# Attention scores from two float32r parts in two row groups of TensorE, with three-bank activations

**Trace summary.** One profiled execution on the slowest core, in us unless ns is written; L12 is line 12 of the kernel. 1 busy time (PEld: TensorE's weight loads), 2 busy tenths in 40 slices (PEclk: granted clock), 3 DMA queues, 4 the chain that ended last, 5 costly groups with the idle time before them and its releaser, 6 DMA issues.

```text
span 864.4 us, 14355 instructions
## 1 busy us (share of the span) xinstructions
PE 768.9 (89%) x4890; PEld 331.0 (38%) x4891; DVE 215.1 (25%) x550; ACT 615.7 (71%) x817; POOL 196.4 (23%) x197
## 2 busy tenths in 40 slices
PE   4599993968999999999999999999999996789980
PEld 3488882422222222222222222222222234688870
DVE  7644444881000000000000000000000017644433
ACT  2143333347999999999999999999999973234332
POOL 4277773460000000000000000000000001477772
PEclk9699996988999999999999999999999997799995
DMA  9511113033000000100000100000000001011114
GB/s 282 205 43 48 47 49 119 31 100 99 25 5 29 29 1 29 30 1 28 28 1 27 28 8 20 28 21 7 28 0 0 1 1 50 24 45 44 49 47 149
DMA packets 24838, 38.96 MB, mean 45 GB/s; under 512 B 4870, under 2 KB 18938, under 8 KB 24291
## 3 DMA queue, kind: packets, MB, share of 16 engines
q1 hardware_dynamic: 19266, 26.62, 9.9%
q0 software_dynamic: 4672, 9.06, 3.6%
q10 hardware_dynamic: 864, 2.82, 0.9%
HBM read 27.69 MB, written 11.21 MB: 45 GB/s over the span
## 4 chain that ended last, share of the span: by engine, by line
PE 68%; issue 9%; POOL 8%; DVE 7%; DMA 5%; ACT 1%; SPq 1%; POOLq 0%; DVEq 0%; ACTq 0%
PE PS L1111 30%; PE PS L1095 29%; POOL xg L678 4%; PE PS L561 3%; DMA xg<-xn_dram,idx 2%; POOL y_dram L683 2%; PE PS L570 2%; DMA shared<-y_dram 1%; PE PS L412 1%; POOL shared L940 1%; DVE X L736 1%; DMA X<-in_L_attn_x 1%; DMA y_dram<-yt,idx 1%; PE PS L553 1%; PE PS L424 1%
## 5 line engine op out<-in xcount | busy, mean ns | idle before, releaser
L1152 ACT ACTIVATE shared<-PS 128x1024 f32<-128x1024 f32 x512 | 495.0, 1022 | 14.0 <-PE PS L1095 6.4
L1111 PE MATMUL PS<-shared,vslot 128*32 128x512 f32 x2048 | 272.3, 604 | 0.7
L1095 PE MATMUL PS<-qslot,kslot 96*128 96x512 bf16 x1024 | 265.6, 382 | 1.5 <-ACT shared L1152 0.9
L1095 PEld LDWEIGHTS PS<-qslot,kslot 96*128 96x128 bf16 x1024 | 79.1, 98 | 276.2 <-ACT shared L1152 210.5
L1176 DVE STREAM_TRANSPOSE Oq<-PS 128x512 f32<-128x512 f32 x16 | 11.5, 717 | 486.0 <-PE PS L1111 486.0
L398 POOL TENSOR_SCALAR XN<-X,mv,rstd 128x128 f32<-128x128 f32 x9 | 7.5, 843 | 536.3 <-DVE rstd L387 536.3
L561 PE MATMUL PS<-xgT,wcur 128*128 128x128 f32 x864 | 112.7, 280 | 5.6 <-DVE wcur L656 2.2
L561 PEld LDWEIGHTS PS<-xgT,wcur 128*128 128x128 f32 x864 | 101.9, 191 | 14.4 <-issue 11.6
L678 POOL DMA_INDIRECT xg<-xn_dram,idx x74 | 73.4, 992 | 60.9 <-DVE idx L481 38.9
L1111 PEld LDWEIGHTS PS<-shared,vslot 128*32 128x32 f32 x2048 | 40.5, 108 | 110.4 <-ACT shared L1152 106.8
L683 POOL DMA_INDIRECT y_dram<-yt,idx x72 | 75.1, 1043 | 31.7 <-issue 18.9
(11 more groups left out here) (146 smaller groups left out, 324.1 us busy)
## 6 DMA issues: line engine op xcount, KB each, us to landing
kslot<-k_dram SPq DMA_DIRECT2D x15, 288.0 KB
qslot<-q_dram SPq DMA_DIRECT2D x15, 288.0 KB
shared<-y_dram SPq DMA_DIRECT2D x16, 256.0 KB, 6.0
xn_dram<-XN SPq DMA_DIRECT2D x2, 1024.0 KB, 6.0
Wgu<-in_L_ffn_Wg SPq DMA_DIRECT2D x1, 1584.0 KB, 9.9
Wgu<-in_L_ffn_Wu SPq DMA_DIRECT2D x1, 1584.0 KB, 14.2
k_dram<-wcur SPq DMA_DIRECT2D x4, 384.0 KB, 2.9
q_dram<-wcur SPq DMA_DIRECT2D x12, 128.0 KB, 2.3
```

Of the source, the lines that this page charges most:

```text
L1095: last = nc.tensor.matmul(PS[:, 2 * (g % GB) + k, :], kslot[0:KR, r, kt * P:(kt + 1) * P], qslot[0:KR, r, (2 * half + k) * CH:(2 * half + ...
L1111: last = nc.tensor.matmul(PS[32 * q:32 * q + 32, 6, :], vslot[:, r, kt, :], EXP[:, v % SLOTS, q * CH:(q + 1) * CH], start=(kt == 0), stop= ...
L1152: nc.scalar.activation(EXP[:, v % SLOTS, half * 2 * CH:(half + 1) * 2 * CH].rearrange("p (b n) -> p b n", b=2), PS[:, b:b + 2, :], ACT.Exp ...
```

**Timings so far.**

- time, median of 3 runs: 865.69 us (864.18 to 868.24)
- span of the profiled execution: 864.4 us, its only time on record
- TensorE products busy: 768.9 us (89%)
- ScalarE busy: 615.7 us (71%)
- score products, 1024: 265.6 us
- value products, 2048 records: 272.3 us
- exponentials, 512: 495.0 us
- chain that ended last: PE 68%, of it 30% value products and 29% score products

**Computes.**

```python
b, s, d_model = x.shape          # 1, 2048, 128
h = NUM_HEAD                     # 16
hd = d_model // h                # 8
scale = jnp.sqrt(jnp.float32(h + D_KV + D_Q))
query = qt_c + qt_r              # (b, h, s, hd), float32
key = kt_c + kt_r
attn = jnp.einsum('bhqd,bhkd->bhqk', query, key) / scale
attn = jax.nn.softmax(attn, axis=-1)
out = jnp.einsum('bhqk,bhkd->bhqd', attn, value)
```

**Change tried.** Query and key are split into two float32r parts; four products of parts make 32 rows, and with 2 shift rows a score product contracts 34 array rows. Query chunks of even number lie in array rows 0 to 63 and those of odd number in rows 64 to 127, and the keys stand in both groups. Scores are counted in units of 512 columns, 64 a head. ScalarE takes three units (1536 columns, three banks) with one activation, 21 such and one of a single unit a head; two sets of three banks alternate, and the value products of successive heads use banks 6 and 7 in turn. The ring of exponentials holds 12 units as before. Two head slots stand in place of three. The preparation stage makes two parts, not three.

```diff
-PARTS = 3
+PARTS = 2
 ROWS = PARTS * PARTS * HD
-KR = 96
-SLOTS = 3
-GB = 3
+KR = ROWS + PARTS
+RG = 2
+GROUP = P // RG
+HALF = T // RG
+SLOTS = 2
+TAKE = 3
+HEAD_UNITS = NT * NC
+HEAD_TAKES = -(-HEAD_UNITS // TAKE)
+RING_TAKES = 4
...
-        qslot = sb("qslot", [P, SLOTS, T], BF16)
-        kslot = sb("kslot", [P, SLOTS, T], BF16)
+        qslot = sb("qslot", [P, SLOTS, HALF], F32)
+        kslot = sb("kslot", [P, SLOTS, T], F32)
...
-                nc.scalar.copy(parts[:, u % 2, 0, :], temp[:, FULL, u % 2, :]).then_inc(part0, 1)
+                nc.scalar.copy(parts[:, u % 2, 0, :].bitcast(F32R), temp[:, FULL, u % 2, :]).then_inc(part0, 1)
...
-                nc.scalar.copy(parts[:, u % 2, 1, :], temp[:, REST, u % 2, :]).then_inc(part1, 1)
...
-                nc.vector.tensor_tensor(parts[:, u % 2, 2, :], temp[:, REST, u % 2, :], parts[:, u % 2, 1, :], ALU.subtract).then_inc(part2, 1)
...
-                nc.gpsimd.tensor_tensor(temp[:, REST, b, :], temp[:, FULL, b, :], parts[:, b, 0, :], ALU.subtract).then_inc(rest1, 1)
+                nc.gpsimd.tensor_tensor(parts[:, b, 1, :], temp[:, FULL, b, :], parts[:, b, 0, :], ALU.subtract).then_inc(rest1, 1)
...
+            for g in range(RG):
+                sp.dma_start(kslot[g * GROUP:g * GROUP + ROWS, r, cols],
+                             k.to_broadcast([PARTS, HD * PARTS, cols.stop - cols.start])).then_inc(done, 16)
...
-                if not (fixed and G < GB):
-                    pe.wait_ge(exped, G - GB + 1)
-                for k in range(2):
-                    last = nc.tensor.matmul(PS[:, 2 * (g % GB) + k, :], kslot[0:KR, r, kt * P:(kt + 1) * P],
-                                            qslot[0:KR, r, (2 * half + k) * CH:(2 * half + k + 1) * CH], start=True, stop=True)
+                if not (fixed and n == 0 and t < 2):
+
+                    pe.wait_ge(exped, n * (SLOTS * HEAD_TAKES) + (t - 1))
+                for j, unit in enumerate(take_units(th)):
+                    kt, c_ = unit // NC, unit % NC
+                    rows = slice(c_ % RG * GROUP, c_ % RG * GROUP + KR)
+                    last = nc.tensor.matmul(PS[:, TAKE * (t % 2) + j, :], kslot[rows, r, kt * P:(kt + 1) * P].bitcast(F32R),
+                                            qslot[rows, r, c_ // RG * CH:(c_ // RG + 1) * CH].bitcast(F32R), start=True, stop=True)
                 last.then_inc(score, 1)
...
-                    last = nc.tensor.matmul(PS[32 * q:32 * q + 32, 6, :], vslot[:, r, kt, :], EXP[:, v % SLOTS, q * CH:(q + 1) * CH],
+                    t, j = divmod(kt * NC + c_, TAKE)
+                    u = (r * HEAD_TAKES + t) % RING_TAKES * TAKE + j
+                    last = nc.tensor.matmul(PS[32 * c_:32 * c_ + 32, V_BANK + r, :], vslot[:, r, kt, :], EXP[:, u, :],
                                             start=(kt == 0), stop=(kt == NT - 1))
...
+                for t in range(SLOTS * HEAD_TAKES):
+                    if ahead_too or t + 2 < SLOTS * HEAD_TAKES:
+                        scores(n, t + 2)
+                    else:
+                        pe.wait_ge(exped, n * (SLOTS * HEAD_TAKES) + (t + 1))
+                    while v < SLOTS * NT and last_take(v) == t:
+                        values(n, v)
+                        v += 1
...
-                    nc.scalar.activation(EXP[:, v % SLOTS, half * 2 * CH:(half + 1) * 2 * CH].rearrange("p (b n) -> p b n", b=2),
-                                         PS[:, b:b + 2, :], ACT.Exp, scale=SCORE_SCALE).then_inc(exped, 1)
+                nc.scalar.activation(EXP[:, u:u + m, :], PS[:, b:b + m, :], ACT.Exp, scale=SCORE_SCALE).then_inc(exped, 1)
```

More of the change, by code:

```diff
@@ L28 @@
 F32 = mybir.dt.float32
+F32R = mybir.dt.float32r
 F16 = mybir.dt.float16
@@ L236, in macaron_block @@
         snext = sb("snext", [P, 2, P], F32)
-        sparts = sb("sparts", [P, PARTS, 2, P], BF16)
-        zeros48 = sb("zeros48", [PARTS * H, P], BF16)
+        sparts = sb("sparts", [P, PARTS, 2, P], F32)
+        zeros32 = sb("zeros32", [PARTS * H, P], F32)
         Oq = sb("Oq", [P, CH], F32)
@@ L246, in macaron_block @@
         xn_dram = [dram(f"xn_dram{f}", [T, D], F32) for f in range(2)]
-        k_dram = dram("k_dram", [P, PARTS, T], BF16)
-        q_dram = dram("q_dram", [H, PARTS, HD, T], BF16)
-        shift_dram = dram("shift_dram", [PARTS, H, T], BF16)
+        k_dram = dram("k_dram", [P, PARTS, T], F32)
+        q_dram = dram("q_dram", [H, RG, PARTS, HD, HALF], F32)
+        shift_dram = dram("shift_dram", [PARTS, H, T], F32)
         y_dram = [dram(f"y_dram{f}", [K2 * T, D], F32) for f in range(2)]
@@ L771, in macaron_block @@
         UNITS = 2 * NC
-        T1, T2, FULL, REST = range(4)
+        T1, T2, FULL = range(3)
         def fold_tensor(pe):
@@ L953, in load_k, with load_q @@
             k = k_dram[rows, :, cols].rearrange("d j n -> (d j) n").unsqueeze(0)
-            sp.dma_start(kslot[0:ROWS, r, cols], k.to_broadcast([PARTS, HD * PARTS, cols.stop - cols.start])).then_inc(done, 16)
-        def load_q(sp, h, r, cols, done):
+            for g in range(RG):
+                sp.dma_start(kslot[g * GROUP:g * GROUP + ROWS, r, cols],
+                             k.to_broadcast([PARTS, HD * PARTS, cols.stop - cols.start])).then_inc(done, 16)
+        def load_q(sp, h, r, cols, groups, done):
             head = slice(h, h + 1) if isinstance(h, int) else bass.ds(h, 1)
-            q = q_dram[head, :, :, cols].rearrange("h i d n -> (h i d) n").unsqueeze(1)
-            sp.dma_start(qslot[0:ROWS, r, cols], q.to_broadcast([PARTS * HD, PARTS, cols.stop - cols.start])).then_inc(done, 16)
+            for g in range(groups):
+                q = q_dram[head, g, :, :, cols].rearrange("h i d n -> (h i d) n").unsqueeze(1)
+                sp.dma_start(qslot[g * GROUP:g * GROUP + ROWS, r, cols],
+                             q.to_broadcast([PARTS * HD, PARTS, cols.stop - cols.start])).then_inc(done, 16)
         def load_shift(sp, h, r, done):
             src = shift_dram[:, h, :] if isinstance(h, int) else shift_dram[:, bass.ds(h, 1), :].rearrange("a h n -> a (h n)")
-            sp.dma_start(qslot[SHIFT_ROW:SHIFT_ROW + PARTS, r, :], src).then_inc(done, 16)
-        HEAD_DMAS = 2
+            src = src.rearrange("a (c g n) -> a g c n", g=RG, n=CH)
+            for g in range(RG):
+                at = g * GROUP + SHIFT_ROW
+                sp.dma_start(qslot[at:at + PARTS, r, :].rearrange("a (c n) -> a c n", n=CH), src[:, g]).then_inc(done, 16)
+        HEAD_DMAS = 2 * RG
         def unbounded(engine_type, eng, ready):
@@ L998, in maxima_tensor @@
                     pe.wait_ge(m_max, h * NT + i if i >= 1 else h * NT + 1)
+                    c_ = i // (CH // P)
+                    rows = slice(c_ % RG * GROUP, c_ % RG * GROUP + KR)
+                    at = c_ // RG * CH + i % (CH // P) * P
                     for k in range(NC):
-                        last = nc.tensor.matmul(PS[:, 4 * (i % 2) + k, :], qslot[0:KR, MAX_SLOT, i * P:(i + 1) * P],
-                                                kslot[0:KR, MAX_SLOT, k * CH:(k + 1) * CH], start=True, stop=True)
+                        last = nc.tensor.matmul(PS[:, 4 * (i % 2) + k, :], qslot[rows, MAX_SLOT, at:at + P].bitcast(F32R),
+                                                kslot[rows, MAX_SLOT, k * CH:(k + 1) * CH].bitcast(F32R), start=True, stop=True)
                     last.then_inc(m_score, 1)
@@ L1026, in attention_sync @@
             early, tail = slice(0, (NC - 1) * CH), slice((NC - 1) * CH, T)
[L1027 to L1031, removed]
+            sp.wait_ge(pads, 6)
             sp.dma_start(shift_dram.rearrange("a h (i n) -> (a h) i n", n=P),
-                         zeros48[:, :].unsqueeze(1).to_broadcast([PARTS * H, NT, P])).then_inc(const_rows, 16)
+                         zeros32[:, :].unsqueeze(1).to_broadcast([PARTS * H, NT, P])).then_inc(const_rows, 16)
             for u in range(UNITS):
                 c_, b = u // 2, u % 2
-                cols = slice(c_ * CH, (c_ + 1) * CH)
                 if b == 0:
                     if c_ == NC - 1:
-                        sp.wait_ge(const_rows, 16 * (SLOTS + 1))
                         sp.wait_ge(parts_out[0], 16 * (NC - 1))
@@ L1043, in attention_sync @@
                         sp.wait_ge(parts_out[1], 16 * PARTS * (NC - 1))
-                        load_q(sp, 0, 0, early, head_in[0])
-                    sp.wait_ge(part2, u + 1)
-                    sp.dma_start(k_dram[:, :, cols], parts[:, b, :, :]).then_inc(parts_out[b], 16)
+                        load_q(sp, 0, 0, slice(0, HALF), 1, head_in[0])
+                        q = q_dram[0:1, RG - 1, :, :, 0:CH].rearrange("h i d n -> (h i d) n").unsqueeze(1)
+                        sp.dma_start(qslot[GROUP:GROUP + ROWS, 0, 0:CH], q.to_broadcast([PARTS * HD, PARTS, CH])).then_inc(head_in[0], 16)
+                    sp.wait_ge(part0, u + 1)
+                    sp.wait_ge(rest1, u + 1)
```

(155 more changed lines are left out.)

51 lines of the change are left out of this document (18 added, 33 removed).

**After the run.** The edit cost 17.1% of the run time.

| | before | after |
|---|---|---|
| time, median | 865.43 us | 1023.63 us (1013.32 to 1034.78, 4 runs) |
| span of the profiled execution | 864.4 us | 1012.3 us (its time 1014.22 us) |
| mean granted TensorE clock | 0.951 | 0.763 |
| ratio | | 1.171, 95% interval 1.165 to 1.176 |

Two of the four executions after were slower, about 1034 us at a mean clock of 0.744 and 0.747, and the ratio leaves them out, so it is smaller than the ratio of the medians.

A forecast was written before the change was run, and what follows sets the result against it. ScalarE was to set the pace after the change, 28.8 us a head in place of 31.5: 43 us less over 16 heads, and 1 us less preparation, 865.7 - 44 = 822 us. Predicted 824 us, range 812 to 862 us.

The forecast's parts named there:

- TensorE sets the pace before: Attention loop before the change: score products of a key tile start 1.96 us apart, values about 0.99 us, scores about 0.97 us.
- ScalarE's price: Attention loop: activations of 1536 columns take 1.46 us and follow each other every 1.35 us.
- ScalarE's floor: Attention loop after the change: 21 x 1.35 + 0.48 = 28.8 us a head, where 31.5 us stand now.
- Its price a column: ScalarE activations: from 512 to 1024 columns time grows from 586 to 1021 ns, 0.85 ns a column.
- The price of the score products: TensorE in the loop: with two row groups together, a tile's four take about 0.49 us in place of 0.97 us.
- The preparation: Preparation stage: loses a cast and a subtraction but gains loads, 1 us less.
- The rival with no gain: Loop: float32r at half rate or groups one after another, scores near 0.97 us, about 857 us; no separate chance given.
- The way to slower: Loop: float32r streams like float32 values, scores 2 x 0.99 us, a tile 2.97 us, about 1120 us; slower 0.16.

**Why the prediction was wrong.**

**The clock was taken for granted.** The forecast was 824 us and the time is 1014 us in the profiled run, a ratio of 1.171 to the kernel before. Every TensorE duration in its sum came from rows at 2.4 GHz, and no step asked what the new products would do to the granted clock. That is the step that failed, and it is the main cause of the outcome. After the change the clock stands at 1.2 GHz for some three fifths of the attention loop, with TensorE busy for nearly all of it; a head then takes 50.7 us in place of 31.1 us, and over the loop 652 - 16 x 31.1 = 154 us are lost.

What takes the clock away is that a score product contracts only 34 array rows, in the changed kernel together with its type. With the change as it is but 64 rows in place of 34 (the 30 more add zero) the kernel took 864.95 us, 0.9999 of the kernel before, the loop at full clock. With 34 rows in place of 96 in the kernel before, and nothing of the change, it took 1301.79 us with the clock at 0.50 from 220 to 1140 us. So the clock can fall without float32r and without gaps. But 34 rows alone are not enough in the changed kernel: the same 34 rows read as bf16 in the two groups kept 0.96 in the loop, and the kernel took 858.08 us. There it is 34 rows together with float32r that lose the clock, and a change of either gives it back. The bf16 score products took less time, 0.55 us for three against 0.66 us; that this is the reason was not tested. What begins and ends a stretch at half clock in the changed kernel is open as well.

The Trainium skill, page "TensorE: Matmul & The Clock Gate", section "What's actually happening", says that the gate is set by how busy the array has lately been. By a busy share of the profile alone this case would not have lost its clock: it was 920.00 of 920.00 us at 0.50 with 34 rows, and 484.26 of 485.00 us at 1.00 with 96 rows in the kernel before. The measurement decides: here the number of rows in use counted too.

**That TensorE sets the pace before was right**, and so was ScalarE's price: activations of 1536 columns were forecast 1.35 us apart, and with 64 rows four of them took 5.48 us in a row and one alone 1.45 us, (5.48 - 1.45) / 3 = 1.34 us apart. ScalarE's floor of 28.8 us a head stands. Its price a column leaned on a copy of 512 columns, 586 ns; the exponential of 512 columns took 616 ns, which changes little.

**The price of the score products was mis-sized**, and with the handover below this is why nothing is gained even at full clock. Two row groups do run together: two products start at the same time. From this the forecast took 0.49 us for a tile's four, some 0.6 us with weight loads. Measured at full clock, three take 0.66 us, 0.22 us each, 0.87 us a tile where 0.97 us stood before. TensorE's work per head is therefore 64 x 0.22 + 16 x 0.99 = 29.9 us, above ScalarE's 28.8 us, where 24 to 25 us had been forecast. One part of it is the type: the weight load of float32r takes 186 ns in the median against 93 ns for bf16, and the third product starts 0.33 us after the pair, with bf16 0.24 us. With bf16 three take 0.55 us, TensorE's work is 64 x 0.183 + 16 x 0.99 = 27.6 us, and a head at full clock took 29.86 us in place of 31.12: of the 2.3 us a head by which the changed kernel misses ScalarE's floor even at full clock, the type holds 1.3 us. The other part is that three products are a pair and one that runs alone. What that costs is open: a kernel with pairs alone, two sets of two banks and 64 rows, took 885.04 us, but there TensorE waited for ScalarE between one pair and the next, and before the values a pair took 0.43 us, no less a product than the set of three.

**The rest is the handover**, the freeing of banks by ScalarE and their refilling by TensorE. With 64 rows TensorE was busy 454.91 of 470 us of the loop, where it had been busy 484.26 of 485: 1 us a head is spent waiting. So 29.9 us of work become about 31 us. The kernel with bf16 products shows the same 1 us: its heads took 29.9 us where ScalarE's floor is 28.8 us and TensorE's work less. With two sets of banks in place of three, TensorE cannot write scores before ScalarE frees a set, and the value products stand in its queue between; the forecast gave this no price. That the lost set is the reason is argued from the waits: no run had the new products with three sets.

**The preparation** was to give 1 us back. Instead the first score product started at 204.7 us in place of 200.8, with 64 rows at 202.1. From there to the last finished head the loop took 705.1 - 202.1 = 503.0 us with 64 rows and 706.7 - 200.8 = 505.9 us before. That is 3 us less and not 16 x (31.58 - 31.12) = 7 us. Up to the first finished head it took 37.2 us in place of 34.8 us, with the clock at 0.50 from 206.8 to 213.6 us, where the kernel before had 1.00. Why the start varies was not looked into.

**The rival with no gain** was put at about 857 us, but its own terms, scores and values as before and 1 us less of preparation, give 865 us. With 64 rows the time did come out there, 864.95 us, but for another reason than float32r at half rate or groups one after another.

**The way to slower** was priced at 1120 us with a wrong mechanism, float32r at the rate of float32. In a row of six products of 98 rows one float32r product took 0.265 us, far from the 0.99 us assumed for a set. That the side was named made the range no better, since the clock was not on the list.

**What to carry to other kernels.**

Before a product is made smaller in rows, ask what it does to the granted clock: with 34 rows a loop whose TensorE never paused ran at 1.2 GHz, and in the changed kernel 64 rows in place of 34 kept the clock at 2.4 GHz. Filling unused rows with zeros on one side cost nothing here (31.1 us a head at full clock with 34 rows and with 64) and is a cheap thing to try when the clock is low and TensorE busy. Products in two row groups start together, but count what stands before and behind a pair (weight loads, an odd product, a product over all rows) before halving their price, and give the handover of banks a price when a set of them is taken out of rotation.

**What the runs showed of the hardware that was not expected.**

- The granted clock depends on more than the time TensorE is busy: 0.50 with 34 rows in one group (bf16, one after another), 0.70 with 34 rows of float32r in two groups, 0.96 with 34 rows of bf16 in two groups, 0.99 to 1.00 with 64 rows in two groups and with 96 in one, each over nearly the whole attention loop and with TensorE busy 93% or more of it.
- Rows of ones against zeros count too: 30 of them in each score product brought the clock from 0.70 to 0.99 and the kernel from 1014 to 865 us.
- A float32r product of 512 columns cost 0.265 us in a row of six with 98 rows, against the 0.99 us in which the four float32 value products of a tile run together; its weight load takes 186 ns, that of bf16 93 to 98 ns.
- Two products in different row groups start within 0.01 us of each other. The Trainium skill states this for small products, at most 4 ns apart (page "TensorE: Matmul & The Clock Gate", section "Why this matters for your kernels"), and the trace agrees. The gain was small here: values followed a pair of float32r products after 0.43 us, where two bf16 products of 96 rows one after the other took 0.97 / 2 = 0.49 us.
